# Attention scores of two heads as a pair of 64-row plain float32 matmuls, and values in two groups of two chunks

### Which function is being tuned?

```python
for i in range(L):                                   # L = 4, H = 16, DH = 64, S = 512
    q, k, val = jnp.split(h @ W_qkv[i], 3, axis=-1)  # each to (b, s, H, DH)
    kr = (r @ W_r[i]).reshape(s_len, H, DH)
    AC = jnp.einsum('bqhd,bkhd->bhqk', q + u, k)
    BD = jnp.einsum('bqhd,khd->bhqk', q + v, kr)
    prob = jax.nn.softmax((AC + BD) * inv_sqrt_d, axis=-1)
    vec = jnp.einsum('bhqk,bkhd->bqhd', prob, val).reshape(b, s_len, H * DH)
    h = layer_norm(h + vec @ W_o[i], ln1_g[i], ln1_b[i])
    ff = jax.nn.relu(h @ W_ff1[i] + b_ff1[i]) @ W_ff2[i] + b_ff2[i]
    h = layer_norm(ff, ln2_g[i], ln2_b[i])
```

### What does the change do?

Queries and keys stay whole in float32, head a of a pair on partitions 64a to 64a+63. At each even step TensorE issues both heads of one query tile, as two 64-row matmuls into two banks; the tiles of a head pair now alternate between heads. The look-ahead is two tiles instead of three. The value matmuls, one chunk of keys in each of the steps 2 to 5 before, are done two chunks at a time in steps 3 and 5, and VectorE's `normalise` moves from step 5 to step 6. The waits on `s_qlo` elsewhere become waits on `s_qhi` for the same head pair.

```diff
@@ -332,13 +332,11 @@
         kr_feat = sb("kr_feat", [P, HP, S])
 
         N_PROB = 4
-        AHEAD = 3
+        AHEAD = 2
         x_hi = sb("x_hi", [P, S], F32R)
         x_lo = sb("x_lo", [P, S], F32R)
-        q_st = sb("q_st", [P, 2, 2, S], F32R)
-        k_sum = sb("k_sum", [P, S])
-        k_hi = sb("k_hi", [P, 2, 2, S], F32R)
-        k_lo = sb("k_lo", [P, 2, 2, S], F32R)
+        q_all = sb("q_all", [P, 2, S])
+        k_all = sb("k_all", [P, 2, S])
         v_tok = sb("v_tok", [P, T, HP // 2 * P])
         neg_max = sb("neg_max", [P, N_PROB])
         sums = sb("sums", [P, 2, 2 * T])
...
@@ -509,29 +507,14 @@
             def _(pool):
                 prev = pool.alloc_register("prev_pool")
                 pool.reg_mov(prev, B)
-                klo_turns = Turns(pool, s_klo, 4, 4)
                 rec_turns, r_turns, hn_turns = Turns(pool, s_rec), Turns(pool, s_r), Turns(pool, s_hn)
                 pool.memset(attn[:], 0.0).then_inc(s_cv, 1)
                 pool.sem_inc(s_res, 1)
 
-                def k_low(it, p):
-
-                    pool.wait_ge(s_khi, (it * HP + p + 1) * 2)
-                    for i in range(4):
-                        a, r, to = i // 2, halves[i // 2], halves[(i + 1) // 2 % 2]
-                        if i >= 1:
-
-
-                            pool.wait_ge(s_klo, (it * HP + p) * 4 + i)
-                        pool.tensor_tensor(k_lo[to, p % 2, a, :], k_sum[r, :],
-                                           k_hi[r, p % 2, a, :].bitcast(F32), ALU.subtract)\
-                            .then_inc(s_klo, 1)
-                    klo_turns.wait()
-
                 def widen():
                     rec_turns.wait()
                     r_turns.wait()
-                    pool.tensor_copy(rec_wide[:], rec[:].rearrange("p (a t) -> p t a", t=T).unsqueeze(3)
+                    pool.tensor_copy(rec_wide[:], rec[:].rearrange("p (t a) -> p t a", t=T).unsqueeze(3)
                                      .to_broadcast([P, T, 2, DH])).then_inc(s_wide, 1)
 
                 def root(count):
...
@@ -589,16 +569,8 @@
 
                 def q_high(it, p):
                     act.wait_ge(s_q, it * HP + p + 1)
-                    for a, r in enumerate(halves):
-                        act.activation(q_st[r, p % 2, a, :], psA[r, :], ACT.Identity,
-                                       bias=u_col[r, p:p + 1]).then_inc(s_qhi, 1)
-
-                def k_double(it, p):
-
-                    for a, r in enumerate(halves):
-                        act.wait_ge(s_khi, (it * HP + p) * 2 + a + 1)
-                        act.activation(k_hi[halves[1 - a], p % 2, a, :], k_hi[r, p % 2, a, :].bitcast(F32),
-                                       ACT.Copy).then_inc(s_kdup, 1)
+                    act.activation(q_all[:, p % 2, :], psA[:], ACT.Identity, bias=u_col[:, p:p + 1])\
+                        .then_inc(s_qhi, 1)
 
                 def v_out(it, n, ps):
                     act.wait_ge(s_v, it * 2 * T + n + 1)
...
@@ -617,7 +589,7 @@
                                    accum_out=sums[:, w % 2, j % 8:j % 8 + 1]).then_inc(s_exp, 1)
 
                 def copy_even(it, j):
-                    w, a, t = j // 8, j % 8 // T, j % T
+                    w, t, a = j // 8, j % 8 // 2, j % 2
                     act.wait_ge(s_T, it * NT + j + 1)
                     act.activation(prob_t[:, w % 2, a, :, t * P:(t + 1) * P],
                                    psT[0].rearrange("p (c q) -> p c q", c=T), ACT.Copy).then_inc(s_ca, 1)
...
@@ -713,26 +682,14 @@
                 dve.memset(prob_t[:, 1], 0.0).then_inc(s_ca, 1)
                 dve.sem_inc(s_attn, 1)
 
-                def q_low(it, p):
-                    for a, r in enumerate(halves):
-                        dve.wait_ge(s_qhi, (it * HP + p) * 2 + a + 1)
-                        dve.scalar_tensor_tensor(out=q_st[halves[1 - a], p % 2, a, :], in0=psA[r, :],
-                                                 scalar=u_col[r, p:p + 1],
-                                                 in1=q_st[r, p % 2, a, :].bitcast(F32),
-                                                 op0=ALU.add, op1=ALU.subtract).then_inc(s_qlo, 1)
-
                 def k_high(it, p):
                     dve.wait_ge(s_k, it * HP + p + 1)
-                    if p >= 1:
-                        dve.wait_ge(s_klo, (it * HP + p) * 4)
-                    dve.tensor_tensor(k_sum[:], psB[:], kr_feat[:, p, :], ALU.add).then_inc(s_ksum, 1)
-                    dve.wait_ge(s_ksum, it * HP + p + 1)
-                    for a, r in enumerate(halves):
-                        dve.tensor_copy(k_hi[r, p % 2, a, :], k_sum[r, :]).then_inc(s_khi, 1)
+                    dve.tensor_tensor(k_all[:, p % 2, :], psB[:], kr_feat[:, p, :], ALU.add)\
+                       .then_inc(s_ksum, 1)
 
                 def least(it, j):
 
-                    w, a = j // 8, j % 8 // T
+                    w, a = j // 8, j % 2
 
                     score_turns.wait()
                     dve.tensor_tensor_reduce(prob[:, j % N_PROB, :], psS[j % 3][:],
...
@@ -831,7 +785,7 @@
                                 variances(ch)
                             if (w, s) in ((1, 6), (7, 2)):
                                 rows_out(rstd_turns)
-                            if s == 5 and w >= 1 and w != 5:
+                            if s == 6 and w >= 1 and w != 5:
                                 normalise(it, w)
                             if (w, s) == (7, 3):
                                 dve.wait_ge(s_xhi, it + 2)
...
@@ -910,17 +864,17 @@
                     three_pass(pe, ps[:], x_hi[:, t], x_lo[:, t], vw_hi[:, c], vw_lo[:, c]).then_inc(s_v, 1)
 
                 def scores(it, j):
-                    w, a, t = j // 8, j % 8 // T, j % T
-                    if j % T == 0:
-                        pe.wait_ge(s_qlo, (it * HP + w) * 2 + a + 1)
-                        pe.wait_ge(s_kdup, (it * HP + w) * 2 + a + 1)
-                        pe.wait_ge(s_klo, (it * HP + w) * 4 + 2 * a + 2)
-                    if j >= 3:
-                        pe.wait_ge(s_max, it * NT + j - 2)
-                    q = q_st[:, w % 2, a, t * P:(t + 1) * P]
-                    pe.matmul(psS[j % 3][:], q, k_hi[:, w % 2, a, :], start=True, stop=False)
-                    pe.matmul(psS[j % 3][:], q, k_lo[:, w % 2, a, :], start=False, stop=True)\
-                        .then_inc(s_S, 1)
+
+                    w, t = j // 8, j % 8 // 2
+                    if t == 0:
+                        pe.wait_ge(s_qhi, it * HP + w + 1)
+                        pe.wait_ge(s_ksum, it * HP + w + 1)
+                    if j >= 2:
+                        pe.wait_ge(s_max, it * NT + j - 1)
+                    q = slice(t * P, (t + 1) * P)
+                    for a, r in enumerate(halves):
+                        pe.matmul(psS[(j + a) % 3][:], q_all[r, w % 2, q], k_all[r, w % 2, :],
+                                  start=True, stop=True).then_inc(s_S, 1)
 
                 def transposes(it, j):
                     pe.wait_ge(s_exp, it * NT + j + 1)
...
@@ -1026,16 +980,14 @@
                         pe.wait_ge(s_bias_dve, (l + 1) * H)
                         for n in range(T):
                             if n == 2:
-                                pe.wait_ge(s_qlo, it * HP * 2 + 2)
+                                pe.wait_ge(s_qhi, it * HP + 1)
                             project_v(n, v_bank[n])
                         spread_rec(it, 0)
-                        for j in range(AHEAD):
-                            if j == 2:
-                                pe.wait_ge(s_vc, it * 2 * T + T)
-                            scores(it, j)
+                        scores(it, 0)
+                        pe.wait_ge(s_vc, it * 2 * T + T)
                         for j in range(NT):
                             w, s = j // 8, j % 8
-                            if j + AHEAD < NT:
+                            if j % 2 == 0 and j + AHEAD < NT:
                                 scores(it, j + AHEAD)
                             transposes(it, j)
                             if s == 0 and w + 1 < HP:
...
@@ -1057,25 +1009,26 @@
                                 project_q(it, w + 1)
                             if w == 0 and 3 <= s < 7:
                                 project_out(it, s - 3)
-                            if w >= 1 and 2 <= s < 6:
-                                prob_v(it, w, s - 2)
+                            if w >= 1 and s in (3, 5):
+                                for n in range(s - 3, s - 1):
+                                    prob_v(it, w, n)
                             if s == 4 and w >= 1:
                                 spread_rec(it, w)
                             if (w, s) == (2, 4):
-                                pe.wait_ge(s_qlo, (it * HP + 4) * 2)
+                                pe.wait_ge(s_qhi, it * HP + 4)
                                 turn_y(it, s_z, s_zt)
                             for f in ff1_at.get((w, s), ()):
```

(19 more changed lines are left out.)

### What did one profiled run look like?

How to read it: one execution, slowest core, us unless ns; L and a number is a source line. 1 busy time by engine, 2 the same in 40 slices (tenths; PEclk the granted TensorE clock), 3 DMA queues, 4 the chain that set the end, 5 groups by cost and what they waited for, 6 DMA issues and landing times. The chain is left out here.

```text
span 2551.5 us, 45701 instructions
## 1 busy us (share of the span) xinstructions
PE 2445.7 (96%) x13516; PEld 1632.6 (64%) x13516; DVE 1759.7 (69%) x4418; ACT 1780.5 (70%) x3701; POOL 930.3 (36%) x806
## 2 busy tenths in 40 slices
PE   7999999999999999999999999999999999987998
PEld 3656566665666666665666666656666666656997
DVE  7767777676767676777767676767767777774224
ACT  5767777777868676777768687767767686843452
POOL 5434343433434343434344344434343433422000
PEclk8999999999999999999999999999999999997999
DMA  2000000001000000010000000000000000030000
GB/s 78 14 11 1 2 1 1 2 9 35 5 12 1 2 1 2 1 34 10 9 7 1 2 1 2 1 35 9 9 7 1 2 1 2 1 92 2 1 0 17
DMA packets 36409, 27.44 MB, mean 11 GB/s; under 512 B 10744, under 2 KB 32640, under 8 KB 35584
## 3 DMA queue, kind: packets, MB, share of 16 engines
q1 hardware_dynamic: 36096, 23.64, 3.2%
HBM read 22.59 MB, written 1.05 MB: 9 GB/s over the span
## 5 line engine op out<-in xcount | busy, mean ns | idle before, releaser
L738 DVE CUSTOM_DVE_ANT_0 prob<-bank,kr_bias 128x512 f32<-128x512 f32 x1024 | 695.8, 685 | 435.0 <-PE bank L922 424.2
L615 ACT ACTIVATE prob<-prob,neg_max 128x512 f32<-128x512 f32 x1024 | 737.3, 720 | 248.8 <-DVE neg_max L738 231.0
L526 POOL TENSOR_TENSOR k_lo<-k_sum,k_hi 64x512 fp32r<-64x512 f32 x512 | 653.7, 1277 | 516.3 <-DVE k_hi L731 486.1
L930 PE MATMUL bank<-ident,prob 128*128 128x128 f32 x4096 | 615.3, 273 | 1.8
L930 PEld LDWEIGHTS bank<-ident,prob 128*128 128x128 f32 x4096 | 502.1, 139 | 154.1 <-issue 20.7
L947 PE MATMUL bank<-prob_t,v_tok 128*64 128x512 f32 x2064 | 557.3, 622 | 3.2 <-issue 3.1
L921 PE MATMUL bank<-k_hi,q_st 128*128 128x512 f32 x1024 | 483.7, 472 | 0.0
L622 ACT ACTIVATE prob_t<-bank 128x512 f32<-128x512 f32 x512 | 301.6, 589 | 151.9 <-PE bank L930 149.2
L922 PE MATMUL bank<-k_lo,q_st 128*128 128x512 f32 x1024 | 402.5, 393 | 0.0
L745 DVE COPY prob_t<-bank 128x512 f32<-128x512 f32 x512 | 351.5, 686 | 37.3 <-PE bank L930 37.3
L921 PEld LDWEIGHTS bank<-k_hi,q_st 128*128 128x128 f32 x1024 | 192.9, 188 | 251.7 <-DVE neg_max L738 123.8
(11 more groups left out here) (173 smaller groups left out, 2905.5 us busy)
## 6 DMA issues: line engine op xcount, KB each, us to landing
prob_t<-in_L_attn_W_qkv SPq DMA_DIRECT2D x4, 1024.0 KB, 5.5
o_w<-in_L_attn_W_o SPq DMA_DIRECT2D x5, 512.0 KB, 3.8
f_w<-in_L_attn_W_ff SPq DMA_DIRECT2D x10, 256.0 KB, 2.7
kr_feat<-in_L_attn_W_r SPq DMA_DIRECT2D x4, 512.0 KB, 3.3
prob_t<-in_L_attn_W_qkv SPq DMA_DIRECT2D x4, 512.0 KB, 6.6
kr_bias<-in_L_ffn_W SPq DMA_DIRECT2D x1, 2048.0 KB, 8.7
kr_bias<-in_L_ffn_W SPq DMA_DIRECT2D x4, 512.0 KB, 9.7
h_tok<-in_L_attn_x SPq DMA_DIRECT2D x4, 256.0 KB, 4.0
```

Of the source, the lines that this page charges most:

```text
L526: pool.tensor_tensor(k_lo[to, p % 2, a, :], k_sum[r, :], k_hi[r, p % 2, a, :].bitcast(F32), ALU.subtract)\
L615: act.activation(prob[:, j % N_PROB, :], prob[:, j % N_PROB, :], ACT.Exp, scale=-1.0, bias=neg_max[:, j % N_PROB:j % N_PROB + 1], accum_ou ...
L738: dve.tensor_tensor_reduce(prob[:, j % N_PROB, :], psS[j % 3][:], kr_bias[:, 2 * w + a, :], -SCALE, 3e38, ALU.add, ALU.min, neg_max[:, j % ...
L930: mm = pe.transpose(psT[j % 2][:, n * P:(n + 1) * P], prob[:, j % N_PROB, n * P:(n + 1) * P], ident[:])
```

### How long did it take before?

| what | before |
|---|---|
| median of 3 runs | 2556.47 us |
| span of the profiled execution | 2551.5 us |
| PE busy | 2445.7 us (96%) |
| PEld (weight loads) busy | 1632.6 us (64%) |
| VectorE busy | 1759.7 us (69%) |
| ScalarE busy | 1780.5 us (70%) |
| GpSimd busy | 930.3 us (36%) |
| mean granted TensorE clock | 0.979 |

### Did it help?

The edit cost 2.9% of the run time.

The changed kernel took 2632.43 us (median of 4 runs, 2628.29 to 2634.08), the kernel before 2557.08 us beside it: ratio 1.0289, 95% interval 1.0277 to 1.0302, about 75 us more. The forecast was 2537 us, in a range of 2475 to 2610.

A forecast was written before the change was run, and what follows sets the result against it. The prediction took TensorE to bound the layer loop; its terms, scores +26, shared switches -34, values -74 and waits +62, summed to -20 us, giving 2537 us, range 2475 to 2610.

The forecast's parts named there:

- TensorE bounds the layer loop.: Layer loop: TensorE is busy 96% of the span, so an operation's distance from start to start counts.
- Whether two 64-row tiles overlap.: Score matmuls: no row shows it; taken to stream side by side as the 64-column value tiles do.
- the feared outcome without overlap: Score matmuls: the two 64-row tiles don't overlap, a pair takes 2.05 us instead of 1.19, time about 2980 us.
- The score pair costs 1.19 us, 0.05 us more than two tiles before: +26 us.: Score matmuls: a 64-row pair takes 1.19 us against 1.14 for two old tiles, over 512 pairs +26 us.
- Scores right behind a value group share a switch, 0.15 us in 224 places: -34 us.: Score pairs right behind value groups: 224 of the 512 share a switch with the values, -34 us.
- Values two chunks at a time: -74 us.: Value matmuls: two chunks together save one switch in and one out, 0.33 us, 224 times, -74 us.
- New waits of 50 to 75 us.: Steps with only scores and transposes: TensorE waits 0.4 to 0.6 us more a head pair, 128 times, +50 to +75.
- they only soften these waits: Halves no longer made by GpSimd, ScalarE and VectorE: mostly off the path, they only soften the new waits.

### Why was the prediction wrong?

**The main cause: the ways into and out of the 64-row score tiles.** A score pair is the two heads' 64-row plain float32 tiles of one query block, 512 pairs in all. With the changed schedule kept and each tile done instead as two full-height fp32r passes, the kernel took 2522.56 us instead of 2632.43: the 64-row float32 pair alone costs about 110 us. Between these two kernels, a pair of steps without values is 0.28 us longer with the 64-row pair (2.67 against 2.94 us), one where the scores stand right behind a value group 0.08 to 0.09 us (3.87 against 3.95).

The price is put together from the distances between starts, as medians over the trace. In the changed kernel the first pass over both tiles takes 0.53 us and the second 0.53, 1.06 us together. With every pair issued twice the passes in the middle took only 0.43 us each. The first of the transposes behind a pair takes 0.165 us instead of 0.109; and when transposes stand in front, the last of them takes 0.20 us instead of 0.03. That is 0.10 + 0.10 + 0.06 + 0.17 = 0.43 us a visit on top of 0.86 us, 1.29 us in all. Behind a projection the part in front is 0.10 us (0.33 against 0.23) and not 0.17. The full-height fp32r passes stream longer, four of 0.23 us, but pay nothing at their edges to other full-height work, so two tiles cost 0.93 us behind a projection and 1.01 to 1.04 us elsewhere. It is the shape and not the type of number: in the changed kernel's trace a full-height plain float32 matmul between transposes takes 0.43 us for each of its passes and nothing more.

The Trainium skill, TensorEngine Tiling (Array Packing), section Key Properties, says that changing the tiling mode drains TensorE and that different tiles can run in parallel. The trace fits both: no weights are loaded ahead across a change (load and matmul both start at 1235.04, again at 1236.10), and two tiles of two passes each took 1.06 us, where four passes in a row would take 1.72. Whether the extra time comes from a drain or from the weights that aren't loaded ahead, no run separates.

**Step by step.**

- *"TensorE bounds the layer loop."* Right. VectorE lost 309 us of work, ScalarE 296 us, GpSimd 654 us, and the kernel got longer all the same.
- *Whether two 64-row tiles overlap.* They do; the feared outcome without overlap, about 2980 us, did not come.
- *The score pair costs 1.19 us, 0.05 us more than two tiles before: +26 us.* This is the step that failed. Measured where no values stand in front it is 0.28 us a pair, by which 512 pairs come to +143 us. Three things make up the 0.23 us between. The new pair costs 1.29 us and not 1.19 (0.10 us): the forecast carried the 1.01 us of a pair of 64-column value tiles over to 64-row tiles, where it was 1.06, and left out the 0.06 us that the first transpose behind pays. The old tile was set at 0.57 us, from a row right behind a value group, where its weights aren't loaded ahead either; behind transposes it took 0.55, behind projections 0.46 (0.05 us for two behind transposes). And with one visit for two tiles, every second group of four transposes has no score tile behind it: its last one takes 0.11 us, where the forecast counted 0.03 in every step (0.08 us).
- *Scores right behind a value group share a switch, 0.15 us in 224 places: -34 us.* The total came out about right, by two errors that cancel. There are only 160 such places, since in the rest other work or no score tile follows, and each saves 0.195 us (0.28 less 0.085): -31 us. What falls away is the 0.17 us that transposes pay in front of a pair. The values' last pass takes 0.52 us instead of 0.42 whether the next scores are 64-row or full-height, and going from one small shape to the other spares neither edge: the first score pass takes 0.53. So even there the new pair costs 0.08 to 0.09 us more. With +26 and -34 the scores were to save 8 us; they cost 143 - 31 = 112.
- *Values two chunks at a time: -74 us.* The size was right: with only this change made to the kernel before, a stretch with the first value group fell by 0.34 us (4.21 to 3.87), one with the second by 0.30, which makes 72 us. But that kernel took 2522.03 us, only 38 us less. In two of the head pairs TensorE stood waiting for the low halves of the queries (0.97 us between two starts that had been 0.41 us apart), and elsewhere for other work. So the halves that the change drops were on the path once values are grouped, and "they only soften these waits" was too weak.
- *New waits of 50 to 75 us.* They came, but smaller and elsewhere. What is left of the 75 us when the terms above are taken off is 35 us, an estimate. The forecast looked for them where a pair of steps holds nothing but scores and transposes, where it gave TensorE 1.9 us of work. There TensorE's own distances come to 2.08 us, and the changed kernel took 2.12, so only 0.04 us is a wait. In the kernel with full-height scores and the same schedule, whose own distances are shorter, it took 2.06 us against 1.80 before. In the changed kernel the worst place is the third head pair's first two steps (4.29 against 3.25 us before, of which 0.28 is the pair). VectorE, ScalarE and TensorE there:

```profile
1245.29 1.11 DVE L747 TENSOR_SCALAR y<-y,mv,rstd 128x128 f32<-128x128 f32 x4
...
1246.31 0.68 DVE L714 TENSOR_TENSOR attn<-bank,rec_row 128x512 f32<-128x512 f32 x1
...
1246.91 0.68 DVE L695 CUSTOM_DVE_ANT_0 prob<-bank,kr_bias 128x512 f32<-128x512 f32 x1
...
1247.64 0.72 ACT L587 ACTIVATE prob<-prob,neg_max 128x512 f32<-128x512 f32 x1 [1.21 <-DVE neg_max L695]
...
1248.50 0.66 PE L884 MATMUL bank<-ident,prob 128*128 128x128 f32 x4 [0.59 <-ACT prob L587]
```

The layer norm's rows (L747) and the attention rows (L714, `normalise`, moved one step later) stand ahead of the score tile's minimum (L695) on VectorE, and with two tiles of look-ahead the delay reaches TensorE as 0.59 us. With the values grouped alone in the old kernel, look-ahead of three tiles, the same stretch already took 3.84 us, so the grouping makes a wait there with the longer look-ahead too. What the shorter look-ahead adds is not shown, since no run changes it alone.

**The account of the 75 us.** By the forecast's own terms: pairs +143 us (forecast +26), scores behind values -31 (forecast -34), values -72 (forecast -74), waits about +35 as what is left (forecast +62). By kernels: grouping the values alone, -38 us. From there, dropping the halves and going to the pairwise schedule with the shorter look-ahead, about 0 (2522.03 to 2522.56 us): the wait for halves goes (4.93 to 4.30 us in the second head pair's steps 4 and 5), other waits come. Then the 64-row float32 pair in place of full-height passes, about +110 us, 98 us of it within iterations and 10 us around their start by the traces. The distances alone give 112 us (352 pairs at 0.28 us, 160 behind values at 0.085), so these 110 us hold next to no wait on balance. The longer pairs cover some waits (2.06 to 2.12 us where only scores and transposes stand) and add others (3.76 to 4.29 us in the third head pair).

### What carries over to other kernels?

Count a small tile by its visit and not by its passes: on either side of a change of tile shape the passes and transposes stand further apart, here by 0.43 us a visit, and two short passes cannot pay for that. A longer visit would gain only slowly: each further pair takes 0.86 us where two full-height fp32r tiles take 0.93, so by an estimate from these numbers about five pairs would have to share a visit to make up for 1.29 us against 1.01 to 1.04.

Take the price of the old operation from all the places where it stands, and with it what it does to its neighbours: here an old tile took 0.46 to 0.57 us, and behind transposes it also cut the last of them from 0.11 to 0.03 us, which the tile alone doesn't show.

Work taken from engines off the path bought nothing here by itself; it was worth something only where another change had made TensorE fast enough to wait for it.

### What did the runs show of the hardware that was not expected?

- Two 64-row plain float32 tiles of 512 columns run fully side by side, 0.43 us for each pass over both, as two 64-column tiles do. A visit of two passes took 1.06 us and one of four 1.92 us, so the edges cost 0.10 us each, and 0.06 us more in the transposes behind and 0.17 us in those in front.
- A change between plain float32 and fp32r at full height costs nothing: the last transpose and the first fp32r pass behind it take 0.34 us together, and four passes of a full-height plain float32 matmul between transposes 1.72 us, 0.43 each.
- A change from 64-column tiles to 64-row tiles is no cheaper than the edges of each: 0.52 us for the last pass of the one and 0.53 us for the first of the other, against 0.42 us inside.
